# Four chained attention blocks on eight cores: a planned step order from new durations, context work in 512-column pieces, norms on VectorE, two pairs of heads per batch

## The chip, the cores and the metric

One Trainium2 chip, eight cores. Each core computes one of the eight sequences on its own, and the cores exchange nothing. The metric is the device time of the slowest core in microseconds, as the median of several executions.

## The reference

`x` is (8, 256, 128), the condition (8, 128), the context (8, 1601, 128). Four layers follow each other on one residual stream. With every LayerNorm over the last 128 elements:

```
L0: ev = softmax((ln(x) Wq)(ctx Wk)^T / sqrt(128)) (ctx Wv)      # one head
    x  = x + gate([ln(x), ev, cond]) * (routed sum of 3 experts) @ out_w
L1: x = x + gate_a * attn(mod(ln(x)))            # unit 0: 16 heads of 8, 256 keys
    x = x + attn(ln(x), ln(context))             # unit 1: 1601 keys
    x = x + gate_m * mlp(mod(ln(x)))             # MLP 0, tanh gelu, 512 wide
L2: x = x + attn(ln(x)) + t_sa                   # unit 2: 256 keys
    x = x + attn(ln(x), context, mask) + t_ca    # unit 3: 1601 keys, masked
    x = x + mlp(ln(x)) + t_mlp                   # MLP 1, gelu
L3: x = x + attn(ada_ln(x), ada_ln(context))     # unit 4: 1601 keys
attn = softmax(q k^T / sqrt(8)) v, per head, then a 128x128 projection
```

The softmax subtracts the row maximum over all keys, so the maximum of a row is computed before its first exponential.

## The kernel before

All 256 rows stay in SBUF as two halves `s` of 128 rows. A unit is one attention layer; 16 heads are 8 pairs, and a pair lies in partitions 0 to 63 and 64 to 127 of a bf16 stack (`q_stack`, `self_stack`, `k_stack`): a float32 product is made of three bf16 parts of each factor, laid out as 56 rows of a head. Eight further rows (32 to 39, `MAXROW`) carry the negated row maximum as two bf16 parts on the query side and a one on the key side, so that the scores come out of TensorE with the maximum already subtracted.

For one half of one unit the steps are:

- `max` (line 1179 and following on TensorE, L1181; `maximum` on VectorE, L1679): scores of one head against 401 keys into one of three ring banks, and VectorE reduces them. 8 pairs x 2 heads x 4 chunks are 64 per half. In units 0 and 2 `self_max` (L1191, L1685) does two heads of 256 keys at once.
- `negated` (VectorE, L1600 to L1602): the maxima of one batch of pairs are reduced, negated and split into `neg_cols`.
- `neg` (TensorE transpose L1197, ScalarE L1442 twice): they are written into rows 32 to 39 of `q_stack` for the pairs of the batch.
- `scores` (L1208) and the exponential (L1449): a turn of four pieces (a pair by 128 keys), 128x1024 into one of two `st` buffers, and then into one of two `probs` buffers.
- `values` (L1229): the turn times `vx`, sums in four groups of 32 partitions of the bank `ob`. A half of a context unit has 26 turns, a half of units 0 and 2 has 4.
- `take` (L1455): the sums of a batch go to `o_sums` once its last turn is summed.
- `spread` (L1241, L1712, L1713), `o_turn` (L1248, L1458), `project` (L1255), the residual and the next norm (L1723, then `norm`, L1508 and following): together with the MLP (`hidden` L1262 and L1464, `mlp_out` L905) and `turn`, `query`, `stack` of the next unit they are the chain that a half goes through between two units.

A batch is `BP` pairs, and there are `BATCHES` of them: 4 and 2 here. So a scores turn needs the maxima of four pairs.

Beside this runs the context work: `ctx_turn` (transposes L923, copies L1301), `ctx_keys` (L932, two ScalarE copies at L1301 per piece), `ctx_split` on GpSimd (L869 to L871), stores and the load of the stack through HBM by SyncE (L769, L792), and `ctx_values` (L940, copies L1309 and L1311). They work in turns of 1024 columns (`TURN`), two per pass.

The norm's inverse root is a guess by bit shift (L1503, L1504) and three Newton steps. For the (block, half) pairs in `ON_POOL` the Newton steps, the normed rows and the bias are done by GpSimd (L883, L884, L723, L728), the rest by VectorE.

The order of all steps is computed when the program is built, by `plan()`: a greedy list scheduler with a cost per step (`COST`), which takes the step that can start first. All engines walk the same list `STEPS` and issue their part of each step, so the list sets the order in every engine's queue. `extras` are context steps with a step after which they may come and a turn by which they are due; `extra` places one in a gap of TensorE.

```
ON_POOL = ((3, 0), (4, 0), (6, 0), (6, 1), (7, 0), (7, 1))
BATCHES, BP = 2, 4
def pieces(u, n):            # which (batch, pair, key tile) turn n holds
    for k in range(PIECES * n, PIECES * (n + 1)):
        b, rest = divmod(k, BP * TILES[u])
        found.append((b, rest % BP, rest // BP))
```

## Time and profile before

| | us |
|---|---|
| median of 3 runs | 517.0 (513.01 to 517.08) |
| the profiled execution, its own time | 515.73 |
| span of its slowest core (core 3), first to last instruction | 513.9 |
| spans of the eight cores | 507.4 to 513.9 |
| mean granted TensorE clock of core 3 | 0.838 |

The page and every row below are of core 3. The 1.8 us between the span and the execution's time are outside of any instruction. The profiled execution is 1.3 us faster than the median.

### The profile page before, as it was taken

What the parts mean: (1) busy time and instruction counts of PE and PEld (TensorE: products, weight loads), DVE (VectorE), ACT (ScalarE), POOL (GpSimd) and SP (SyncE); (2) the same over time, 40 slices, a digit from 0 to 9 for tenths busy, and PEclk for the clock granted to TensorE, in tenths of its full rate; (3) what the DMA queues carried; (4) which work ended last, traced back from release to release, by engine and by line L of the source; (5) the groups of instructions that cost most, each with busy time, mean ns of one, the idle gap of its engine ahead of it and who ended that gap; (6) DMA issues with size and microseconds to landing.
All of it is one profiled execution on the core that took longest, in us unless ns stands there. A gap on an engine that the chain in (4) does not pass through costs nothing.

```text
span 513.9 us, 13672 instructions; the slowest of 8 cores (507.4 to 513.9 us)
## 1 busy us (share of the span) xinstructions
PE 424.0 (83%) x5522; PEld 264.7 (51%) x5522; DVE 306.3 (60%) x802; ACT 289.1 (56%) x406; POOL 91.2 (18%) x135
## 2 busy tenths in 40 slices
PE   1779959687899889877657789998897989889986
PEld 1468746366145446555643542544564646546643
DVE  2571366625979586620248479867853694679910
ACT  2311345564048676876536621767676737758785
POOL 2920524870000072200000000003422002200000
PEclk9988779578659897989767955989997986979989
DMA  7983000466000056400000000002470000000000
GB/s 216 309 272 87 0 1 2 96 158 197 0 1 3 1 134 167 153 3 1 1 0 2 2 1 0 3 3 66 129 254 5 4 1 1 3 1 3 8 3 8
DMA packets 9152, 29.56 MB, mean 58 GB/s; under 512 B 1010, under 2 KB 2035, under 8 KB 8580
## 3 DMA queue, kind: packets, MB, share of 16 engines
q1 hardware_dynamic: 9092, 28.69, 19.6%
q8 instruction: 47, 0.77, 0.6%
q14 instruction: 13, 0.11, 0.1%
HBM read 21.12 MB, written 9.20 MB: 59 GB/s over the span
## 4 chain that ended last, share of the span: by engine, by line
PE 59%; DVE 17%; ACT 15%; issue 7%; DMA 1%; SPq 1%; ACTq 0%
PE banks L1229 16%; DVE chunk_max L1679 10%; PE banks L1181 9%; PE st L1208 8%; ACT probs L1449 6%; PE st L905 4%; PE st L940 3%; ACT q_stack L1442 2%; PE banks L1241 2%; PE st L932 2%; PE st L1063 2%; PE banks L1047 1%; PE banks L1144 1%; PE banks L905 1%; DMA columns<-in_columns 1%
## 5 line engine op out<-in xcount | busy, mean ns | idle before, releaser
L1679 DVE TENSOR_REDUCE chunk_max<-banks 128x1 f32<-128x401 f32 (+1 forms) x384 | 195.3, 566 | 53.3 <-PE banks L1181 50.3
L1449 ACT ACTIVATE probs<-st 128x1024 f32<-128x1024 f32 x172 | 172.7, 1023 | 48.3 <-PE st L1208 45.3
L1229 PE MATMUL banks<-probs,v_ones 128*16 128x128 f32 (+1 forms) x2752 | 119.0, 296 | 11.8 <-ACT probs L1449 10.1
L1181 PE MATMUL banks<-k_stack,q_stack 64*128 64x401 bf16 (+1 forms) x384 | 116.5, 379 | 14.1 <-DVE chunk_max L1679 9.0
L1229 PEld LDWEIGHTS banks<-probs,v_ones 128*16 128x16 f32 (+1 forms) x2752 | 63.9, 101 | 45.2 <-ACT probs L1449 26.6
L1208 PE MATMUL st<-q_stack,k_stack 64*128 64x128 bf16 (+1 forms) x1248 | 72.8, 232 | 4.7 <-ACT q_stack L1442 3.0
L1181 PEld LDWEIGHTS banks<-k_stack,q_stack 64*128 64x128 bf16 x384 | 30.7, 97 | 74.6 <-issue 71.4
L1208 PEld LDWEIGHTS st<-q_stack,k_stack 64*128 64x128 bf16 (+1 forms) x1248 | 49.9, 101 | 23.6 <-issue 15.7
L869 POOL TENSOR_TENSOR kf<-kf,k_parts 128x401 f32<-128x401 f32 (+1 forms) x12 | 11.4, 948 | 210.0 <-ACT k_parts L1301 210.0
L1442 ACT ACTIVATE q_stack<-banks 8x512 bf16<-8x512 bf16 x40 | 23.6, 589 | 44.0 <-PE banks L1197 43.4
L1712 DVE RECIPROCAL den_inv<-banks 128x16 f32<-128x16 f32 x10 | 2.6, 257 | 47.9 <-PE banks L1241 47.9
L905 PE MATMUL st<-parts,const_bits 128*128 128x128 bf16 x336 | 26.0, 244 | 5.5 <-DVE parts L1707 3.7
L1685 DVE TENSOR_REDUCE chunk_max<-banks 128x2 f32<-128x512 f32 x32 | 20.6, 684 | 12.4 <-PE banks L1191 12.3
L905 PEld LDWEIGHTS st<-parts,const_bits 128*128 128x128 bf16 x336 | 23.7, 112 | 8.2 <-DVE parts L1707 5.3
L883 POOL TENSOR_SCALAR root<-rstd,root 128x1 f32<-128x1 f32 x18 | 6.1, 341 | 80.5 <-DVE rstd L1504 79.3
L1191 PE MATMUL banks<-self_stack,q_stack 64*128 64x256 bf16 x64 | 12.2, 334 | 5.5 <-DVE chunk_max L1685 3.0
L1723 DVE TENSOR_TENSOR x<-x,banks 128x128 f32<-128x128 f32 x12 | 3.4, 286 | 22.3 <-PE banks L905 12.4
L940 PE MATMUL st<-main_weights,ctxT 128*128 128x128 f32 (+1 forms) x78 | 15.5, 380 | 0.0
L835 POOL TENSOR_SCALAR k_parts<-ctx_rows,ctx_mv,ctx_rstd 128x128 f32<-128x128 f32 (+1 forms) x13 | 10.3, 811 | 29.0 <-DVE ctx_rstd L1541 29.0
L940 PEld LDWEIGHTS st<-main_weights,ctxT 128*128 128x128 f32 (+1 forms) x78 | 14.5, 283 | 1.2 <-ACT probs L1449 0.4
L1241 PE MATMUL banks<-const,o_sums 128*128 128x36 f32 x80 | 11.1, 286 | 4.3 <-ACT o_sums L1455 3.9
L1705 DVE TENSOR_TENSOR whole<-whole,parts 128x128 f32<-128x128 f32 x14 | 4.1, 289 | 16.8 <-ACT parts L1408 16.8
(211 smaller groups left out, 461.4 us busy)
## 6 DMA issues: line engine op xcount, KB each, us to landing
k_stack<-stack_image SPq DMA_DIRECT2D x6, 1601.0 KB, 11.6
stack_image<-k_parts SPq DMA_DIRECT2D x18, 400.2 KB, 5.8
main_weights<-in_weights_main SPq DMA_DIRECT2D x1, 2304.0 KB, 23.2
stack_image<-in_fixed_rows SPq DMA_DIRECT2D x8, 200.1 KB
const_bits<-in_const_bits SPq DMA_DIRECT2D x1, 1568.0 KB, 27.2
k_stack<-in_weights_proto SPq DMA_DIRECT2D x1, 1408.0 KB, 11.9
k_stack<-in_weights_sequence SPq DMA_DIRECT2D x1, 1284.5 KB, 16.0
ctx_rows<-in_ctx_rows SPq DMA_DIRECT2D x1, 832.0 KB, 8.3
```

Of the source, the lines that this page charges most:

```text
L869: link(pool.tensor_tensor(kf[:, at], kf[:, at], k_parts[:, 0, at], ALU.subtract))
L905: ins = pe.matmul(dst, lhs, rhs, start=(n == 0), stop=(n == len(pairs) - 1), skip_group_check=True)
L940: ins = pe.matmul(buf[0:r, at:at + D], src[:, 128 * t:128 * t + r], weight, start=True, stop=True, skip_group_check=True)
L1181: pe.matmul(free_bank(step)[:, 0:n], q_stack[head, pair, half(s)], stack(u)[head, pair, c * MXW:c * MXW + n], start=True, stop=True).then_ ...
L1191: ins = pe.matmul(buf[:, k * T:(k + 1) * T], q_stack[head, pair, half(s)], stack(u)[head, pair, 0:T], start=True, stop=True, skip_group_ch ...
L1208: ins = pe.matmul(buf[0:r, at:at + QH], stack(u)[head, BP * b + i, t * 128:t * 128 + r], q_stack[head, BP * b + i, half(s)], start=True, s ...
L1229: ins = pe.matmul(ob[32 * k:32 * k + VW, (at % 2) * T + par * QH:(at % 2) * T + (par + 1) * QH], vx[VALUES_OF[u]][0:r, t, head, :], probs[ ...
L1241: ins = pe.matmul(heads[:, b, par], o_sums[:, b, half(par)], pick[:, par], start=True, stop=True, skip_group_check=True)
L1442: ins = act.activation(q_stack[at, BP * b:BP * (b + 1), half(s)], buf[at, 0:QH].unsqueeze(1).to_broadcast([MAXROWS, BP, QH]), ACT.Copy)
L1449: act.activation(p, buf, ACT.Exp, scale=SCALE8).then_inc(st_read, 1)
L1679: dve.tensor_reduce(chunk_max[:, i, par, c:c + 1], buf[:, 0:min(MXW, NC - c * MXW)], AX.X, ALU.max).then_inc(ring_read["dve"], 1)
L1685: dve.tensor_reduce(chunk_max[:, 2 * i:2 * i + 2, par, 0], buf.rearrange("p (k n) -> p k n", k=2), AX.X, ALU.max).then_inc(ring_read["dve" ...
```

## The change

- `BATCHES, BP = 4, 2`: a batch has two pairs. `negated`, `neg` and `take` come four times per half in place of twice, each `neg` writes 8x256 in place of 8x512, and `spread` has 8 products of 18 columns in place of 4 of 36.
- Context work in pieces of 512 columns (`CTXW`): four pieces per pass in place of two.
- `ON_POOL = ()`: all norms wholly on VectorE. The guess takes one VectorE instruction less.
- The one-rows of the self keys come from one more K=1 product per pair (`max_rows`, `ones_row`), so that `self_stack` is two steps of four pairs with one ScalarE copy each, in place of one step with four ScalarE copies with a bias.
- `gelu_set` and `exp_set`: a dummy activation on ScalarE after the last `take` of unit 1 and after `hidden` of MLP 0's second half, to load the table there.
- The planner has other costs, a cost by part for context steps, a model of table loads, other due points for `extras`, and it places an extra in a gap only if ScalarE has room too. The key pieces of unit 3 may now come from the start of unit 1, those of unit 4 in unit 2, and the value pieces of unit 4 at the start of unit 3.

```diff
-BATCHES, BP = 2, 4
+BATCHES, BP = 4, 2
+CTXW = 512
-TURNS_OF_CTX = -(-CT * 128 // TURN)
+TURNS_OF_CTX = -(-CT * 128 // CTXW)
-ON_POOL = ((3, 0), (4, 0), (6, 0), (6, 1), (7, 0), (7, 1))
+ON_POOL = ()
...
-    "max": (0.13, ("DVE", 0.52)), "self_max": (0.16, ("DVE", 0.66)), "negated": (None, ("DVE", 0.62)),
+    "max": (0.15, ("DVE", 0.51)), "self_max": (0.21, ("DVE", 0.66)), "negated": (None, ("DVE", 0.66)),
...
-NEEDED_AHEAD = 2
+NEEDED_AHEAD = 4
...
-    extras += [(("ctx_ratio",), ("take", 1, 0, 0), (1, 0, 8))]
-    extras += [(("ctx_keys", 3, c), ("take", 1, 0, 0), (1, 0, 12 + 5 * c)) for c in range(TURNS_OF_CTX)]
+    extras += [(("ctx_keys", 3, c), None, (1, 0, 8 + 4 * c)) for c in range(TURNS_OF_CTX)]
...
-    extras += [(("ctx_keys", 4, c), ("take", 2, *last), (3, 0, 15 + 5 * c)) for c in range(TURNS_OF_CTX)]
+    extras += [(("ctx_keys", 4, c), None, (3, 0, 8 + 4 * c)) for c in range(TURNS_OF_CTX)]
...
-            if extra(gap=first[1] - busy["PE"] + 0.3):
+            gap, act_free = first[1] - busy["PE"] + GAP_OVER, first[1] + cost_of(first[2])[0] + DRAIN + ACT_OVER
+            if first[2][0] in ("max", "self_max"):
+                gap, act_free = max(gap, busy["DVE"] - busy["PE"] - 0.2), act_free + 3.0
+            if extra(gap=gap, act_free=act_free):
...
+            if (u, s, n) == (1, HALVES - 1, TURNS[u] - 1):
+                emit(("gelu_set",))
...
+                    products = [(to_stack[:, kind, pair, part, :], parts[:, kind, step[2], part, :]) for part in range(3)]
+                    if kind:
+                        products += [(max_rows[:, n, :], ones_row)]
...
-                for j in range(GP):
-
-                    ins = act.activation(dst[:, j], buf[:, j], ACT.Identity, bias=const[:, CONST_MAX + j:CONST_MAX + j + 1])
+                act.activation(self_stack[:, GP * g:GP * (g + 1), half(s)], buf, ACT.Copy).then_inc(st_read, 1)
...
+            def gelu_set(step):
+                act.activation(set_wanted[:], col("cond_1024"), ACT.Gelu_apprx_tanh)
+
+            def exp_set(step):
+                act.activation(set_wanted[:], col("cond_1024"), ACT.Exp)
...
-                link(dve.tensor_scalar(a.bitcast(I32), v.bitcast(I32), 1, None, ALU.logical_shift_right))
-                return dve.tensor_scalar(y.bitcast(I32), a.bitcast(I32), -1.0, float(0x5f3759df), ALU.mult, ALU.add)
+                return dve.tensor_scalar(y.bitcast(I32), v.bitcast(I32), -0.5, float(0x5f3759df), ALU.mult, ALU.add)
```

What the new order is shows in the queues. On TensorE, at the start of unit 1, the queue before has all maxima of four pairs and then the first transpose of negated maxima (L1181 max, L1197 `neg`, L905 the query stack):

```order
L905 MATMUL st<-parts,const_bits 128x128 x24
L1181 MATMUL banks<-k_stack,q_stack 128x401 x6
L1181 MATMUL banks<-k_stack,q_stack 128x398 x2
L1181 MATMUL banks<-k_stack,q_stack 128x401 x6
L1181 MATMUL banks<-k_stack,q_stack 128x398 x2
L1181 MATMUL banks<-k_stack,q_stack 128x401 x6
L1181 MATMUL banks<-k_stack,q_stack 128x398 x2
L1181 MATMUL banks<-k_stack,q_stack 128x401 x6
L1181 MATMUL banks<-k_stack,q_stack 128x398 x2
L1181 MATMUL banks<-k_stack,q_stack 128x401 x3
L1197 MATMUL banks<-const_bits,neg_cols 128x128
L1181 MATMUL banks<-k_stack,q_stack 128x401 x3
```

Of the changed kernel, the same place (L1205 is the max, L1221 `neg`, L955 the keys of unit 3, L930 the query stack of the second half):

```order
L930 MATMUL st<-parts,const_bits 128x128 x24
L1205 MATMUL banks<-k_stack,q_stack 128x398 x2
L1205 MATMUL banks<-k_stack,q_stack 128x401
L955 MATMUL st<-ctxT,main_weights 128x512
L1205 MATMUL banks<-k_stack,q_stack 128x401 x2
L955 MATMUL st<-ctxT,main_weights 128x512
L1205 MATMUL banks<-k_stack,q_stack 128x401 x3
L955 MATMUL st<-ctxT,main_weights 128x512
L1205 MATMUL banks<-k_stack,q_stack 128x398 x2
L955 MATMUL st<-ctxT,main_weights 128x65
L1205 MATMUL banks<-k_stack,q_stack 128x401 x3
L1221 MATMUL banks<-const_bits,neg_cols 128x128
```

Six maxima stand ahead of this stretch, in front of and between the query and value products. From the first maximum to the first scores turn of unit 1 there were 38 maxima and now there are 23; the same two numbers hold for unit 3. The key pieces of unit 3 stand among them; before they stood between scores turns of unit 1. At the other end, 13 scores turns of unit 1 and 14 of unit 4 stood behind the unit's last maximum, and now 10 and 11 do.

On VectorE, at the end of unit 3, the queue before has the last maxima of unit 3, `negated` (L1600 to L1602), the split of unit 4's first query (L1705 to L1707) and then the maxima of unit 4:

```order
L1679 TENSOR_REDUCE chunk_max<-banks 128x1 x4
L1600 TENSOR_REDUCE neg_max<-chunk_max 128x8
L1601 CAST neg_cols<-neg_max 128x4x2
L1602 TENSOR_TENSOR neg_cols<-neg_max,neg_cols 128x4x2
L1705 TENSOR_TENSOR whole<-whole,parts 128x128
L1706 CAST parts<-whole 128x128
L1707 TENSOR_TENSOR parts<-whole,parts 128x128
L1679 TENSOR_REDUCE chunk_max<-banks 128x1 x30
```

Of the changed kernel (L1628 to L1630 are `negated`, L1733 to L1735 the split, L1707 the maxima):

```order
L1707 TENSOR_REDUCE chunk_max<-banks 128x1
L1628 TENSOR_REDUCE neg_max<-chunk_max 128x4
L1629 CAST neg_cols<-neg_max 128x2x2
L1630 TENSOR_TENSOR neg_cols<-neg_max,neg_cols 128x2x2
L1707 TENSOR_REDUCE chunk_max<-banks 128x1 x2
L1733 TENSOR_TENSOR whole<-whole,parts 128x128
L1734 CAST parts<-whole 128x128
L1735 TENSOR_TENSOR parts<-whole,parts 128x128
L1707 TENSOR_REDUCE chunk_max<-banks 128x1 x14
L1628 TENSOR_REDUCE neg_max<-chunk_max 128x4
L1629 CAST neg_cols<-neg_max 128x2x2
L1630 TENSOR_TENSOR neg_cols<-neg_max,neg_cols 128x2x2
```

The split of unit 4's query now stands 14 maxima and one `negated` ahead of unit 3's end, and unit 4's maxima follow at once.

## Rows read from the trace of the kernel before

**Rows 1.** The page: busy time, share and instructions of each engine

```profile
PE 424.0 (83%) x5522; PEld 264.7 (51%) x5522; DVE 306.3 (60%) x802; ACT 289.1 (56%) x406; POOL 91.2 (18%) x135
```

**Rows 2.** Busy time by stretch: from, to, length, each engine, clock, DMA share, GB/s

```profile
117.60:128.50 10.90, 7.93 (x70) 6.61 (x69) 5.15 (x25) 4.79 (x13) 0.00 (x0) 0.84 0.57 184
128.50:147.80 19.30, 16.60 (x48) 4.39 (x49) 18.91 (x41) 1.47 (x3) 0.00 (x0) 0.61 0.00 0
147.80:224.10 76.30, 68.41 (x1112) 40.42 (x1108) 53.11 (x122) 55.41 (x71) 15.44 (x28) 0.90 0.29 78
224.10:241.20 17.10, 14.66 (x320) 9.01 (x320) 0.00 (x0) 13.54 (x16) 0.00 (x0) 0.90 0.01 2
241.20:268.30 27.10, 17.74 (x120) 15.64 (x120) 8.20 (x38) 10.88 (x24) 0.00 (x0) 0.69 0.00 1
268.30:291.50 23.20, 17.02 (x244) 10.05 (x242) 15.78 (x45) 15.77 (x23) 0.00 (x0) 0.85 0.01 2
291.50:305.40 13.90, 11.27 (x68) 7.12 (x67) 9.10 (x32) 4.92 (x11) 0.00 (x0) 0.55 0.01 1
305.40:320.90 15.50, 14.05 (x41) 3.70 (x42) 15.11 (x33) 1.42 (x4) 0.00 (x0) 0.50 0.00 0
320.90:492.40 171.50, 154.28 (x2556) 94.15 (x2552) 124.03 (x281) 120.10 (x146) 21.57 (x44) 0.90 0.12 36
390.50:402.10 11.60, 9.41 (x126) 6.78 (x119) 1.66 (x6) 7.34 (x13) 0.58 (x2) 0.71 0.01 2
474.70:492.40 17.70, 16.65 (x341) 10.84 (x341) 14.66 (x33) 14.65 (x17) 0.00 (x0) 1.00 0.03 7
492.40:509.80 17.40, 14.54 (x320) 9.07 (x320) 0.02 (x1) 13.54 (x15) 0.00 (x0) 0.90 0.01 3
```

**Rows 3.** The timeline, TensorE: a turn at full clock, then one at half clock

```profile
465.27 0.63 PE L1229 MATMUL banks<-probs,v_ones 128*16 128x128 f32 x16
466.01 0.39 PE L1208 MATMUL st<-q_stack,k_stack 64*128 64x128 bf16 x8
...
322.15 1.05 PE L1229 MATMUL banks<-probs,v_ones 128*16 128x128 f32 x16
```

**Rows 4.** The costliest groups: busy us, mean ns, idle before and its releaser

```profile
L1442 ACT ACTIVATE q_stack<-banks 8x512 bf16<-8x512 bf16 x40 | 23.6, 589 | 44.0 <-PE banks L1197 43.4
L940 PE MATMUL st<-main_weights,ctxT 128*128 128x128 f32 (+1 forms) x78 | 15.5, 380 | 0.0
L1241 PE MATMUL banks<-const,o_sums 128*128 128x36 f32 x80 | 11.1, 286 | 4.3 <-ACT o_sums L1455 3.9
L932 PE MATMUL st<-ctxT,main_weights 128*128 128x512 f32 (+1 forms) x24 | 10.8, 584 | 0.0
L1455 ACT ACTIVATE o_sums<-banks 128x256 f32<-128x256 f32 x20 | 7.7, 385 | 9.0 <-PE banks L1229 8.8
L1197 PE MATMUL banks<-const_bits,neg_cols 128*128 128x128 bf16 x20 | 4.8, 240 | 6.7 <-DVE chunk_max L1685 2.3 <-DVE neg_cols L1602 2.2 <-DVE chunk_max L1679 2.1
L1464 ACT ACT_TABLE_LOAD x4 | 5.1, 1283 | 0.1
```

**Rows 5.** The timeline, VectorE: maxima of the lead-in; `negated`; Newton steps to the bias

```profile
128.47 6.83 DVE L1679 TENSOR_REDUCE chunk_max<-banks 128x1 f32<-128x401 f32 x14 [1.88 <-PE banks L1181]
270.85 0.17 DVE L1600 TENSOR_REDUCE neg_max<-chunk_max 128x8 f32<-128x8 f32 x1
271.27 0.20 DVE L1602 TENSOR_TENSOR neg_cols<-neg_max,neg_cols 128x8 bf16<-128x8 f32 x1
...
245.02 0.22 DVE L1517 SCALAR_TENSOR_TENSOR root<-rstd,root 128x1 f32<-128x1 f32 x1
246.75 0.29 DVE L728 TENSOR_TENSOR x<-x,biases 128x128 f32<-128x128 f32 x1
```

**Rows 6.** The timeline: a small VectorE operation while GpSimd works

```profile
86.49 2.87 POOL L852 MEMSET v_ones<- 128x3328 f32 x1
87.29 2.11 DVE L1601 CAST neg_cols<-neg_max 128x8 bf16<-128x8 f32 x1
```

114 lines of the change are left out of this document (66 added, 48 removed).

## The prediction

> **What bounds the kernel now.** I read the page first: TensorE is busy for 83% of the span, VectorE 60%, ScalarE 56% [rows 1]. Shares over the whole span mix stages with different limits, so the busy times by stretch come second, cut at the maxima, exponentials and takes of each unit [rows 2]. Four kinds of stretch show.
>
> - A lead-in of maxima alone: 128.5 to 147.8 (unit 1) and 305.4 to 320.9 (unit 3). VectorE is full (18.91 of 19.3, 15.11 of 15.5), ScalarE idle (1.47, 1.42), the granted clock falls to 0.61 and 0.50.
> - Mixed stretches with maxima, scores and values: 147.8 to 224.1 and 320.9 to 492.4, 247.8 us together. TensorE is busy for 68.41 + 154.28 = 222.7 us, 90%; VectorE for 53.11 + 124.03 = 177.1, 71%; ScalarE for 175.5, 71%. TensorE binds there. The cleanest part, 474.7 to 492.4, has TensorE at 16.65 of 17.7 (94%) and VectorE at 83%. The worst is 390.5 to 402.1: unit 3's maxima are over, unit 4's first query isn't there, VectorE does 1.66 us of work in 11.6.
> - Tails without maxima: 224.1 to 241.2 and 492.4 to 509.8, VectorE at 0.
> - The chain between units 1 and 2 (241.2 to 268.3) and the short units.
>
> The turn itself, third, in the timeline: values 0.63 us and scores 0.39 us at full clock, values 1.05 at half [rows 3].
>
> **The change part by part**, against the profiled execution's 515.7 us (span 513.9 and 1.8 around it); the median of the runs is 517.0.
>
> *Lead-ins.* From the first maximum to the first scores turn there are 23 maxima in place of 38, in units 1 and 3. 14 maxima took 6.83 us [rows 5], 0.488 each, so 15 fewer are 7.3 us, twice: **-14.6**. The context pieces now in the lead-ins are TensorE's and ScalarE's, which have room. Unit 3's start is different: from 291.5 to 305.4 TensorE is busy for 11.27 of 13.9 at a clock of 0.55 [rows 2], and unit 4's value pieces (a third of the 15.5 us of L940 [rows 4], 5.2 us) go there. Hidden it costs 0, exposed 5.2; nearest is TensorE's 81% there, so I take **+3**, and **+1** for unit 1.
>
> *Mixed stretches.* I add up TensorE's work, since it binds. 13 turns of 1.02 us, less the overlap of matmuls that the timeline counts twice (about 0.95), leave 4.3 us of the clean stretch's 16.65 for its maxima (33 VectorE instructions), 0.13 each. Now: 30 maxima more, +3.9; three turns more twice (from the tails), 6 x 0.95 = +5.7; the key pieces of units 3 and 4 leave, two thirds of L932's 10.8 [rows 4], -7.2, and the value pieces of unit 4, -5.2; `spread` in four places from 8 records to 16, one being 11.1 / 10 = 1.1 us [rows 4], +4.4; 12 `neg` transposes at 0.24 [rows 4], +2.9. Sum +4.5: 227.2 us. At the 90% of before that is 252 us of time, at the clean 94% it is 242. The 11.6 us hole closes, since the split of unit 4's query now stands a batch ahead of unit 3's last maximum. That alone lifts the share above 90%; I take 93%: 244.3 us, **-3.5**. VectorE must follow: 177.1 + 30 x 0.488 + 12 more `negated` at 0.62 (from 270.85 to 271.47 [rows 5]) + 5 norms whose Newton steps and end move to it, 2.0 us each (245.02 to 247.04 [rows 5]) = 209.1 us, 86% of 244.3. That is above the 83% of the clean stretch: VectorE stands close behind TensorE, and this is the weak place of the forecast. ScalarE: the 8x256 copy of `neg` isn't in the trace; it lies between 0 and the 8x512's 589 ns, and I take the 385 ns of `take`, whose rows are 256 long too [rows 4]. Then `neg` costs 30.8 us in place of 23.6, and `take` 15.4 in place of 7.7; 15 us on an engine at 71%, hidden by TensorE. If a copy stays at 589, another 16 us are to be hidden.
>
> *Tails.* Unit 1's 13 turns took 17.1 us [rows 2], 1.32 each. Three fewer, twice: **-7.9**. The longer `spread` stands open at both ends: **+2.2**.
>
> *Into unit 1* (117.6 to 128.5). Before, all stacks of both halves stood ahead of the first maximum; now it follows the first half's. The second half's part of the chain goes behind it: 0 to 5.4, half of the 10.9 us [rows 2], less 1.1 for `spread`. The key stack's load may not be there earlier, so I stay near the lower end: **-1.5**.
>
> *Between units 1 and 2* (27.1 us). A table load of 1283 ns [rows 4] stands between `hidden`'s products and the gelu and goes behind the last `take`, where ScalarE waits for the chain; one VectorE step less in two norms; `ctx_turn` moves behind `hidden`. Against it the 16 more products of `self_stack` and a key piece at half clock. **-2.5**.
>
> *Units 0 and 2.* Unit 2 lasts 23.2 us with VectorE at 15.78 and ScalarE at 15.77 [rows 2]. Four more `negated` are 2.5 us on VectorE, four more `take`, each now behind every turn and awaited by the next, 1.5 on ScalarE; unit 4's keys add a third of L932's 10.8, 3.6 us, to TensorE, and more than that to ScalarE. Against it the first exponential comes two maxima earlier. Bounds -1.5 and +7; **+2.5**. Unit 0, which had its key pieces before, **+1.5**.
>
> *A lock.* At 87.29 a cast of 8 columns took 2.11 us and ended with GpSimd's memset, begun at 86.49 for 2.87 [rows 6]. The changed kernel has twice as many such casts, and `ctx_split` of unit 4 now runs beside unit 2's eight `negated`. The cast lost 1.9 us against the 0.20 of its neighbour at 271.27 [rows 5]. Eight `negated` that lose between 0 and 1.9 us each are 0 to 15 us; at 0.75, nearer to the lower end since that memset is long, 6 us. The Trainium skill says in "SBUF — State Buffer", "Who interferes with whom", that VectorE and GpSimd share one port pair as an exclusive lock held for a whole instruction, and that a `tensor_reduce` never takes it. By that the maxima are safe and only `negated`, splits and norms suffer; with it the sum ends 6 us higher, without it the sum stands. This case's row agrees with the lock; that norms leave GpSimd makes it rarer.
>
> **Sum**: -14.6 + 3 + 1 - 3.5 - 7.9 + 2.2 - 1.5 - 2.5 + 2.5 + 1.5 = -19.8. 515.7 - 19.8 = 495.9; I say **496.0 us**.
>
> **The rivals.**
>
> *Everything overlaps better* (chance 0.18): the share of TensorE in the mixed stretches reaches the clean 94% and the clock stays up. Of the lead-in's low clock the mixed stretch inherits a turn or more at 1.05 in place of 0.63; context products within the lead-in speak for a clock that doesn't fall, the 0.73 and 0.55 of stretches with gaps against it. 242 in place of 244.3, 4 us for the clock, and the +4 of the lead-ins at 0: -10, 486.
>
> *The lock* (0.12): the 6 us above, 502. For it the 2.11 us cast; against it that the sum has GpSimd idle in the rest of unit 2, where a `negated` took 0.62 [rows 5].
>
> *The gain stays out* (0.12): TensorE's share remains 90% (+8), unit 2 goes to its bound (+4.5), the context pieces of unit 3's start are wholly exposed (+2.2): 511, within 1% or just faster.
>
> *VectorE becomes the bound, slower* (0.08): in the mixed stretches the 209.1 us need more time than before. The place is there; the price is 209.1 / share - 244.3. At the share of before, 71%, 294.5 us: +50. It decides at 209.1 / (244.3 + 19.8) = 79%: below that the kernel is slower. I take half way, 75%: 278.8, +34.5, 530. For it: two queues that must both run at over 85% in order, three ring banks, and no row of this kernel with that but the lead-in, where VectorE has 98% and TensorE nothing else to do. Against it: TensorE was the one that held VectorE up.
>
> **How the numbers follow.** Forecast 0.50, rivals 0.18, 0.12, 0.12, 0.08. The forecast's own spread is some 8 us on each side. The range 480 to 512 leaves out half of the slower rival's cases and more, and the far end of the first; together 0.15 to 0.2. A measurement of this kernel can tell about 1% from no change, 5 us: faster than 511.8 are the forecast, the first two rivals and a quarter of the third, 0.83; within 1% most of the third and a little of the fourth, 0.10; slower 0.07.
>
> **What would show it.** Right: 7 us less from first maximum to first exponential of units 1 and 3; no VectorE hole at the end of unit 3; tails of 10 and 11 turns, about 13 us; TensorE near 93% and VectorE near 86% in the mixed stretches; unit 2 near 26 us; the copies of `neg` near 385 ns. Wrong: VectorE waiting for TensorE's maxima or TensorE waiting for ring banks; copies of `neg` still at 589; unit 2 over 30 us; casts of 0.6 us and over in a row. If the mixed stretches take more than 264 us, the forecast fails.

## The result and the profile after

| | before | after |
|---|---|---|
| median, us | 517.3 (513.0 to 527.4) | 521.4 (519.1 to 524.9) |
| profiled execution, us | 515.7 | 519.9 |
| span of its slowest core, us | 513.9 (core 3) | 518.1 (core 0) |

The ratio of after to before is 1.0092, with a 95% interval of 1.0063 to 1.012: about 1% slower. The forecast was 496.0 us, with a range of 480 to 512 and a chance of 0.07 for slower. It failed in direction and in range. In some executions the cores of one die show a lower granted clock and the time is some per cent longer: the ratios and the medians of the experiments leave those out, and only the stretches of e1 come from one.

Busy time and share of each engine in the changed kernel, to be read against [rows 1]:

```profile
PE 435.6 (84%) x5654; PEld 280.8 (54%) x5654; DVE 321.9 (62%) x895; ACT 305.4 (59%) x479; POOL 73.0 (14%) x87
```

Each of the three engines is busy for longer, TensorE by 11.6 us. Where the time went is seen by stretch, cut at the same events as [rows 2] (from, to, length, each engine's busy time, granted clock, DMA share, GB/s), core 0:

```profile
89.70:129.70 40.00, 31.71 (x279) 19.71 (x279) 20.71 (x58) 22.63 (x44) 15.16 (x20) 0.60 0.57 143
129.70:137.20 7.50, 7.10 (x49) 6.05 (x48) 4.13 (x19) 3.25 (x8) 0.00 (x0) 0.65 0.03 13
137.20:151.80 14.60, 11.71 (x77) 5.82 (x76) 12.96 (x28) 8.14 (x18) 3.54 (x5) 1.00 0.18 41
151.80:238.50 86.70, 75.67 (x1267) 45.34 (x1266) 65.25 (x164) 59.86 (x83) 15.88 (x21) 0.94 0.23 62
238.50:250.20 11.70, 9.23 (x200) 6.29 (x200) 0.00 (x0) 9.90 (x12) 0.00 (x0) 1.00 0.01 3
250.20:274.70 24.50, 19.61 (x130) 15.07 (x130) 7.92 (x37) 13.12 (x28) 0.00 (x0) 0.80 0.00 1
274.70:308.30 33.60, 28.17 (x270) 17.57 (x268) 18.76 (x57) 20.28 (x40) 9.36 (x12) 0.65 0.45 134
314.60:329.00 14.40, 11.02 (x80) 6.23 (x82) 12.57 (x30) 4.65 (x12) 0.00 (x0) 0.90 0.00 1
329.00:500.90 171.90, 155.30 (x2675) 95.79 (x2672) 139.44 (x348) 123.62 (x166) 0.00 (x0) 0.95 0.01 3
500.90:513.60 12.70, 10.12 (x226) 6.80 (x224) 0.04 (x1) 9.33 (x11) 0.00 (x0) 1.00 0.01 3
```

Set beside the same stretches of before, in the order of the program (the terms of the forecast in the third column; the start of before lasts 84.2 us, its unit 0 33.4, its lead-in of unit 3 23.3 from the first maximum, at 297.6, to the first exponential):

| stretch | before | forecast | measured |
|---|---|---|---|
| start to unit 0's first maximum | 84.2 | 0 | +5.5 |
| unit 0 | 33.4 | +1.5 | +6.6 |
| into unit 1 | 10.9 | -1.5 | -3.4 |
| the two lead-ins | 19.3, 23.3 | -10.6 | -4.7, -8.9 |
| the mixed stretches | 76.3, 171.5 | -3.5 | +10.4, +0.4 |
| the two tails | 17.1, 17.4 | -5.7 | -5.4, -4.7 |
| between units 1 and 2 | 27.1 | -2.5 | -2.6 |
| unit 2 | 23.2 | +2.5 | +10.4 |
| into unit 3, and the end | 6.1, 4.1 | 0 | +0.2, +0.4 |
| sum | | -19.8 | +4.2 |

So what was to get shorter got shorter, by 29.7 us, more than was forecast. The rest grew by 33.9: the start, units 0 and 2, and the mixed stretches of units 1, 3 and 4, that is, the stretches in which maxima, scores and values run side by side.

Three places in the trace show how. The first is the stack of the self keys: TensorE's weight loads in the changed kernel (start, length, engine, line, count, idle before), at half clock:

```profile
72.25 0.26 PEld L930 LDWEIGHTS st<-parts,const_bits 128*128 128x128 bf16 x2
72.70 0.10 PEld L930 LDWEIGHTS st<-const_bits 1*128 1x128 bf16 x1 [0.20 <-issue]
72.92 0.23 PEld L930 LDWEIGHTS st<-parts,const_bits 128*128 128x128 bf16 x3
73.35 0.10 PEld L930 LDWEIGHTS st<-const_bits 1*128 1x128 bf16 x1 [0.20 <-issue]
```

and the matmuls of experiment e1, core 1, where the one-row products have 128 rows, two at half clock and two at full:

```profile
70.55 0.53 PE L930 MATMUL st<-parts,const_bits 128*128 128x128 bf16 x3
70.97 0.53 PE L930 MATMUL st<-parts,const_bits 128*128 128x128 bf16 x3
...
72.23 0.33 PE L930 MATMUL st<-parts,const_bits 128*128 128x128 bf16 x3
72.45 0.33 PE L930 MATMUL st<-parts,const_bits 128*128 128x128 bf16 x3
```

A group of three products and a one-row product starts every 0.65 us (72.70 to 73.35), where four products of 128 rows take 0.42 at the same clock. At full clock it is 0.43 (80.92 to 81.35) for 0.22. The weight load of the one-row product waits 0.20 us and starts with its matmul (72.70 and 72.71), while in the run of products without a one-row one that follows, the loads start at 77.82 and the matmuls at 78.04.

The second is `spread`, in unit 2 of the changed kernel, then in unit 2 of experiment e2, which is the changed kernel with four pairs per batch:

```profile
295.41 3.60 PE L1265 MATMUL banks<-const,o_sums 128*128 128x18 f32 x16
305.12 3.13 PE L1265 MATMUL banks<-const,o_sums 128*128 128x18 f32 x16 [0.49 <-ACT o_sums L1483]
299.05 0.26 DVE L1740 RECIPROCAL den_inv<-banks 128x16 f32<-128x16 f32 x1 [5.47 <-PE banks L1265]
```

```profile
289.94 1.08 PE L1265 MATMUL banks<-const,o_sums 128*128 128x36 f32 x8 [0.50 <-ACT o_sums L1483]
```

and in the changed kernel once more, at the end of unit 1, at full clock:

```profile
248.23 1.96 PE L1265 MATMUL banks<-const,o_sums 128*128 128x18 f32 x16 [0.50 <-ACT o_sums L1483]
```

Halving the columns hardly makes a record shorter (1.96 / 16 = 0.12 us for 1.08 / 8 = 0.135), and at half clock the 16 take 3.6 us. In units 0 and 2 the clock is mostly half (0.60 and 0.65 in the rows above). VectorE stands idle for 5.47 us ahead of the reciprocal, and the last 3.6 of them are these products.

The third, the groups of the batch steps (busy, mean ns, idle and what ended it), against [rows 4]:

```profile
L1464 ACT ACTIVATE q_stack<-banks 8x256 bf16<-8x256 bf16 x80 | 30.1, 376 | 11.8 <-PE banks L1221 10.4
L1265 PE MATMUL banks<-const,o_sums 128*128 128x18 f32 x160 | 25.7, 308 | 2.0 <-ACT o_sums L1483 2.0
L1483 ACT ACTIVATE o_sums<-banks 128x256 f32<-128x256 f32 x40 | 15.3, 383 | 18.0 <-PE banks L1253 17.9
L1629 DVE CAST neg_cols<-neg_max 128x4 bf16<-128x4 f32 x40 | 10.5, 263 | 1.4
```

The copies of `neg` take 376 ns, where 385 was assumed. `spread` takes 25.7 us where before took 11.1. The casts take 263 ns on average, 0.17 or 0.18 us each where GpSimd is idle.

### The profile page after: what moved, and what is told of

Same layout as the page of the kernel before. It is cut to its first block, busy times and chain, and to the rows that moved or that the text cites. A ratio compares the mean times of both kernels' runs of the same rounds, so it can differ in the third digit from the quotient of the medians.

```text
span 518.1 us, 14127 instructions; the slowest of 8 cores (513.4 to 518.1 us)
## 1 busy us (share of the span) xinstructions
PE 435.6 (84%) x5654; PEld 280.8 (54%) x5654; DVE 321.9 (62%) x895; ACT 305.4 (59%) x479; POOL 73.0 (14%) x87
## 3 DMA queue, kind: packets, MB, share of 16 engines
q1 hardware_dynamic: 9092, 28.83, 20.1%
## 4 chain that ended last, share of the span: by engine, by line
PE 66%; DVE 18%; ACT 8%; issue 5%; DMA 1%; SPq 1%; ACTq 0%
PE banks L1253 17%; DVE chunk_max L1707 11%; PE banks L1205 10%; PE st L930 7%; PE st L1232 6%; PE banks L1265 5%; ACT probs L1471 5%; PE st L962 2%; PE banks L930 2%; PE st L1085 2%; PE banks L1166 2%; PE banks L1215 2%; PE banks L1069 1%; DVE chunk_max L1713 1%; PE st L955 1%
## 5 line engine op out<-in xcount | busy, mean ns | idle before, releaser
L1707 DVE TENSOR_REDUCE chunk_max<-banks 128x1 f32<-128x401 f32 (+1 forms) x384 | 195.1, 566 | 37.8 <-PE banks L1205 35.7
L1471 ACT ACTIVATE probs<-st 128x1024 f32<-128x1024 f32 x172 | 172.4, 1024 | 52.6 <-PE st L1232 49.8
L1205 PE MATMUL banks<-k_stack,q_stack 64*128 64x401 bf16 (+1 forms) x384 | 99.5, 345 | 25.8 <-DVE chunk_max L1707 18.4
L1253 PEld LDWEIGHTS banks<-probs,v_ones 128*16 128x16 f32 (+1 forms) x2752 | 64.0, 100 | 39.3 <-ACT probs L1471 15.2
L1205 PEld LDWEIGHTS banks<-k_stack,q_stack 64*128 64x128 bf16 x384 | 29.2, 93 | 75.8 <-issue 71.0
L1232 PE MATMUL st<-q_stack,k_stack 64*128 64x128 bf16 (+1 forms) x1248 | 70.0, 223 | 0.2 <-ACT q_stack L1464 0.2
L1464 ACT ACTIVATE q_stack<-banks 8x256 bf16<-8x256 bf16 x80 | 30.1, 376 | 11.8 <-PE banks L1221 10.4
L930 PE MATMUL st<-parts,const_bits 128*128 128x128 bf16 x336 | 32.2, 249 | 0.7 <-ACT probs L1471 0.6
L1713 DVE TENSOR_REDUCE chunk_max<-banks 128x2 f32<-128x512 f32 x32 | 22.0, 689 | 13.5 <-PE banks L1215 13.2
L930 PEld LDWEIGHTS st<-parts,const_bits 128*128 128x128 bf16 x336 | 24.2, 112 | 7.0 <-issue 2.0
L1265 PE MATMUL banks<-const,o_sums 128*128 128x18 f32 x160 | 25.7, 308 | 2.0 <-ACT o_sums L1483 2.0
L1265 PEld LDWEIGHTS banks<-const,o_sums 128*128 128x128 f32 x160 | 24.6, 243 | 4.6 <-ACT o_sums L1483 3.8
L1483 ACT ACTIVATE o_sums<-banks 128x256 f32<-128x256 f32 x40 | 15.3, 383 | 18.0 <-PE banks L1253 17.9
L1221 PE MATMUL banks<-const_bits,neg_cols 128*128 128x128 bf16 x40 | 9.7, 243 | 13.4 <-DVE neg_cols L1630 10.2
L1221 PEld LDWEIGHTS banks<-const_bits,neg_cols 128*128 128x128 bf16 x40 | 4.0, 99 | 22.9 <-DVE neg_cols L1630 17.7
L1451 ACT ACTIVATE q_stack<-st 128x512 bf16<-128x512 f32 x16 | 9.6, 597 | 9.0 <-PE st L930 8.9
L1215 PE MATMUL banks<-self_stack,q_stack 64*128 64x256 bf16 x64 | 14.2, 356 | 0.1
L860 POOL TENSOR_SCALAR k_parts<-ctx_rows,ctx_mv,ctx_rstd 128x128 f32<-128x128 f32 (+1 forms) x13 | 10.3, 821 | 26.7 <-DVE ctx_rstd L1569 26.7
```

The costliest lines, as they stand in the source:

```text
L930: ins = pe.matmul(dst, lhs, rhs, start=(n == 0), stop=(n == len(pairs) - 1), skip_group_check=True)
L1205: pe.matmul(free_bank(step)[:, 0:n], q_stack[head, pair, half(s)], stack(u)[head, pair, c * MXW:c * MXW + n], start=True, stop=True).then_ ...
L1215: ins = pe.matmul(buf[:, k * T:(k + 1) * T], q_stack[head, pair, half(s)], stack(u)[head, pair, 0:T], start=True, stop=True, skip_group_ch ...
L1221: pe.transpose(free_bank(step).bitcast(BF16)[:, 0:QH], neg_cols[:], identb).then_inc(ring_full, 1)
L1232: ins = pe.matmul(buf[0:r, at:at + QH], stack(u)[head, BP * b + i, t * 128:t * 128 + r], q_stack[head, BP * b + i, half(s)], start=True, s ...
L1253: ins = pe.matmul(ob[32 * k:32 * k + VW, (at % 2) * T + par * QH:(at % 2) * T + (par + 1) * QH], vx[VALUES_OF[u]][0:r, t, head, :], probs[ ...
```

## The experiments

The table gives the stretches of each kernel in us, as medians over the eight cores of its profiled execution, cut at the first VectorE maximum of a unit, its first exponential and the reciprocal in its last `spread`. "Rest" is everything from a context unit's first exponential on, mixed stretch and tail together; for units 3 and 4 it runs through both.

| kernel | start | unit 0 | lead-in 1 | rest 1 | units 1-2 | unit 2 | lead-in 3 | rest 3-4 | median | ratio |
|---|---|---|---|---|---|---|---|---|---|---|
| before | 82.3 | 33.4 | 19.4 | 92.9 | 26.7 | 23.4 | 23.0 | 186.7 | 517.3 | 1 |
| after | 89.6 | 38.2 | 14.6 | 97.7 | 23.9 | 33.5 | 14.4 | 184.6 | 521.4 | 1.0092 |
| e1 | 84.4 | 38.1 | 15.1 | 96.6 | 22.5 | 33.6 | 14.4 | 184.7 | 513.8 | 0.9926 |
| e2 | 89.1 | 31.1 | 20.1 | 89.2 | 23.4 | 24.6 | 21.8 | 172.6 | 499.9 | 0.9672 |
| e3 | 84.0 | 31.1 | 20.1 | 87.4 | 21.5 | 25.2 | 21.9 | 172.9 | 490.7 | 0.9496 |
| e4 | 83.5 | 38.9 | 15.0 | 100.2 | 26.7 | 30.5 | 15.6 | 189.8 | 525.3 | 1.016 |
| e5 | 84.3 | 31.0 | 13.6 | 95.2 | 22.5 | 25.3 | 13.7 | 185.1 | 500.3 | 0.9679 |
| e6 | 84.9 | 38.1 | 23.1 | 85.6 | 21.1 | 33.5 | 22.2 | 172.4 | 507.9 | 0.9831 |
| e7 | 84.5 | 31.1 | 20.1 | 82.9 | 22.0 | 25.6 | 22.2 | 172.2 | 489.2 | 0.9466 |
| e8 | 84.5 | 31.1 | 19.5 | 91.8 | 23.0 | 23.2 | 26.1 | 172.0 | 500.3 | 0.9679 |
| e9 | 83.6 | 34.2 | 19.6 | 90.2 | 20.5 | 26.3 | 21.6 | 176.4 | 504.0 | 0.9744 |
| e10 | 85.1 | 31.0 | 13.2 | 100.9 | 22.5 | 22.8 | 13.1 | 206.6 | 525.0 | 1.0118 |
| e11 | 83.9 | 31.1 | 20.1 | 87.2 | 24.3 | 27.0 | 21.4 | 171.8 | 493.9 | 0.9542 |
| e12 | 84.5 | 32.6 | 20.2 | 86.2 | 21.3 | 27.0 | 23.2 | 174.1 | 497.6 | 0.9619 |
| e13 | 84.0 | 31.1 | 22.2 | 96.7 | 22.4 | 23.6 | 23.4 | 195.8 | 526.6 | 1.0191 |
| e14 | 84.8 | 31.0 | 13.7 | 96.6 | 22.4 | 24.4 | 13.7 | 189.8 | 507.2 | 0.9809 |
| e15 | 83.8 | 30.9 | 20.0 | 89.1 | 21.1 | 25.2 | 21.9 | 175.6 | 497.0 | 0.9618 |
| e17 | 89.6 | 38.2 | 12.8 | 95.6 | 23.8 | 33.5 | 12.3 | 170.8 | 500.1 | 0.9662 |
| e18 | 84.0 | 33.4 | 14.2 | 86.8 | 26.8 | 23.4 | 18.0 | 176.1 | 489.5 | 0.9469 |

Differences in us between experiments are differences of these ratios times 517. Most intervals of the ratios are 0.003 to 0.004 on each side; that of e3 is 0.9465 to 0.9527. Wider ones are named. e6 to e9, e11 to e13 and e15 are edits of e3; of longer edits only the lines that matter are shown.

**e1, one-row products over 128 rows.** The constant rows are read over all 128 partitions, of which only the first is not zero, so that the same products have 128 rows like their neighbours.

```diff
-        max_rows = bits[0:1, CONST_BF16 - (GP + 1) * D:]
+        max_rows = bits[:, CONST_BF16 - (GP + 1) * D:]
```

> The changed kernel, but the product that adds the one-rows to the self keys reads all 128 partitions of its constants (rows 1 to 127 are zero) instead of one partition. Same number of products, same order, same result. Theory A (the change of the stationary operand's height, 128 rows to 1 row and back, stops weight loads from running ahead and costs about 0.2 us each time; two self units of 16 such products): the self_stack stage of unit 0, 72 to 85 us in the profile, gets 4 to 5 us shorter, unit 2's 2 to 4, the kernel 6 to 8 us faster than the changed one, near 514. Theory B (the added products cost only their own 0.07 to 0.1 us, the loss is in the batches): within 1 us of the changed kernel, near 521.

Measured: 513.8 us, ratio 0.9926 (0.9878 to 0.9974). The start falls from 89.6 to 84.4 us and the stretch between units 1 and 2 from 23.9 to 22.5; no other stretch falls by more than 1.1 us. The one-row form costs 8.6 us by the ratios, with some 3 us of uncertainty, and it is the form and not the number of products, which is unchanged. Theory A holds, though between the units the gain is under the 2 to 4 us that it had for unit 2. Not all of it is the wait itself: 16 groups at 0.21 to 0.23 us each make 3.5 of the start's 5.2 us, and from 72.3 to 77.4 us the granted clock is 0.50 on seven cores of the changed kernel (0.74 on the eighth), where the cores of e1 have 0.74 to 1.00.

**e2, four pairs; e3, both.** e2 is the changed kernel with the batches of before, e3 has e1's edit as well.

```diff
-BATCHES, BP = 4, 2
+BATCHES, BP = 2, 4
```

> The changed kernel with four pairs per batch again (BATCHES, BP = 2, 4), all else as changed; the planner makes a new order for it. Theory A (batches of two pairs lose in units 0 and 2, 17 us longer together than before, of which spread's 16 records at 3.6 us in place of 1.1 and serial take/values steps are most, and win 7 us in each of the two lead-ins and 4 in the tail): units 0 and 2 get 10 to 13 us shorter, lead-ins 14 us longer, tails 7 longer: within 1% of the changed kernel, 518 to 527. Theory B (the batches are the whole loss): 10 us or more faster than the changed kernel, 510. Theory C (the batches are the one gain in the change): 535 or more.

> Both edits: one-row products over 128 partitions and four pairs per batch. If the effects are independent, the difference to e2 is that of e1 to the changed kernel (6 to 8 us by theory A of e1, 0 to 1 by B).

Measured: e2 499.9 us, ratio 0.9672; e3 490.7 us, ratio 0.9496. That is theory B for e2, at twice its size. From e2 to e3 the one-row form costs 9.1 us, as from the changed kernel to e1. The batches of two pairs alone cost 22 us within this change, and the rest of the change, without them and without the one-row form, gains 26 us. Of e2, unit 0, the lead-in of unit 1, unit 2, the lead-in of unit 3 and its mixed stretch, core 2:

```profile
89.90:121.00 31.10, 23.91 (x268) 14.62 (x267) 20.72 (x45) 20.15 (x33) 15.07 (x20) 0.82 0.40 92
133.50:153.60 20.10, 17.56 (x57) 5.25 (x58) 19.27 (x42) 4.48 (x10) 15.03 (x20) 0.68 0.45 122
266.50:291.10 24.60, 19.59 (x250) 11.09 (x248) 16.89 (x45) 17.47 (x28) 9.35 (x12) 0.86 0.43 103
298.00:320.20 22.20, 18.91 (x96) 7.90 (x98) 20.21 (x45) 5.32 (x12) 0.00 (x0) 0.73 0.15 60
320.20:474.40 154.20, 142.83 (x2489) 87.38 (x2484) 128.87 (x309) 113.61 (x136) 0.00 (x0) 0.94 0.01 3
```

Unit 2 has 28 ScalarE instructions in place of 40 and the clock is 0.86 in place of 0.65. TensorE has 20 fewer matmuls there, yet is busy for 8.6 us less: the clock and the long `spread` are a large part of that.

**e4, two pairs in the kernel before.**

```diff
-BATCHES, BP = 2, 4
+BATCHES, BP = 4, 2
```

> The kernel before with two pairs per batch (BATCHES, BP = 4, 2) and nothing else; its planner orders it with the old costs. Theory A (the batches by themselves are about even): 512 to 522. Theory B (batches lose whatever the order): 525 or more. Theory C (batches gain and the rest of the change loses it): 508 or less. In units 0 and 2 the spread of 16 records is to take over 3 us where the clock is at half, near 2 at full.

Measured: 525.3 us, ratio 1.016, at the edge of theory B. Under the old planner too, two pairs shorten the lead-ins (by 4.4 and 7.4 us) and lengthen units 0 and 2 (by 5.5 and 7.1) and the rest (by 7.3 and 3.1). So the loss comes with the batches under either planner, but not its size: 8 us here, 22 within the change.

**e5 and e6, two pairs in one kind of unit.** A batch size per unit in e3: two pairs in the context units alone (e5), or in units 0 and 2 alone (e6).

```diff
-BATCHES, BP = 2, 4
+BPS = (4, 2, 4, 2, 2)      # e6: (2, 4, 2, 4, 4)
+BATCHES = [PAIRS // bp for bp in BPS]
```

> e3 (one-rows over 128 rows, four pairs everywhere) with two pairs per batch in the context units 1, 3 and 4 alone; units 0 and 2 keep four. Theory: by stage, two pairs win 13 us in the lead-ins of units 1 and 3 and lose 8 + 12 us between their first exponential and their last spread, so the context units lose about 7 us in all: 498 us, ratio to before 0.963. Rival: all of the 24 us between e1 and e3 come from units 0 and 2, and the context units at least break even: 485 to 491 us, ratio 0.94 to 0.95.

> The complement: e3 with two pairs per batch in units 0 and 2 alone. Theory: units 0 and 2 each last 9 us longer (a serial chain of maximum, negated, transpose, copy, scores, exponential, values, take for each batch, with eight links in place of four), 509 us, ratio 0.985. Rival (the loss sits in the context units' mixed stretches): below 497 us, ratio under 0.96.

Measured: e5 500.3 us, ratio 0.9679; e6 507.9 us, ratio 0.9831. Both theories hold, with 9 us for the context units and 17 for units 0 and 2. The two add up to more than the 22 us of both together; each has some 2.4 us of uncertainty. In e5 the lead-ins are 6.5 and 8.2 us shorter than e3's, and the rest is 7.8 and 12.2 longer: 14.7 won and 20.0 lost, a loss of 5.3 us by these medians where the ratios give 9. In e6 unit 0 is 7.0 and unit 2 8.3 us longer.

**e7, norms on GpSimd again.**

```diff
-ON_POOL = ()
+ON_POOL = ((3, 0), (4, 0), (6, 0), (6, 1), (7, 0), (7, 1))
```

> e3 with six of the norms back on GpSimd, as before. Theory: norms on VectorE alone are part of the 25 us that the rest of the change gains; a norm on GpSimd takes some us longer in a chain that a half waits for, two of them in the chain between units 1 and 2 (block 3) and in block 4: 494 to 497 us, ratio 0.955 to 0.960. Rival: VectorE is the busier engine with the norms on it, and the place of the norm makes no difference: 491 us, ratio 0.95.

Measured: 489.2 us, ratio 0.9466 (0.9429 to 0.9503), which overlaps e3's. With four pairs, norms on VectorE alone gain nothing: the theory falls. By median this is the fastest kernel measured here, and it beats both kernels of the case.

**e8, context pieces late.** The due points of `ctx_turn`, `ctx_split` and `ctx_ratio` go back with them.

```diff
-    extras += [(("ctx_keys", 3, c), None, (1, 0, 8 + 4 * c)) ...]
-    extras += [(("ctx_keys", 4, c), None, (3, 0, 8 + 4 * c)) ...]
+    extras += [(("ctx_keys", 3, c), ("take", 1, 0, 0), (1, 0, 12 + 3 * c)) ...]
+    extras += [(("ctx_keys", 4, c), ("take", 2, *last), (3, 0, 15 + 3 * c)) ...]
```

> e3 with the context pieces due as late as before: keys of unit 3 after unit 1's first take, keys of unit 4 after unit 2, and so none of them in the lead-in of unit 1, in unit 2 or in unit 3's lead-in ahead of its exponentials. All else as in e3. Theory: filling the lead-ins and unit 2 with TensorE work is worth most of the 25 us, since TensorE binds in the mixed stretches: a third of 10.8 us of key products twice (7.2 us) and the full-clock gain, 499 to 503 us, ratio 0.965 to 0.973. Rival: the pieces cost as much in the lead-ins as they free later: 491 us, ratio 0.95, and the gain is from the order by measured durations.

Measured: 500.3 us, ratio 0.9679: the early pieces are worth 9 us, as the theory had it. They show in the rest of unit 1 (4.4 us) and in the lead-in of unit 3 (4.2 us); unit 2 gives back 2.0.

**e9, the old durations in the planner.** `COST` of before for every step but the context pieces, with `self_stack` halved for its two steps.

```diff
-DRAIN, HOP, LOAD = 0.12, 0.06, 17.0
+DRAIN, HOP, LOAD = 0.2, 0.06, 17.0
-TABLE = 1.28
+TABLE = 0.0
-NEEDED_AHEAD = 4
+NEEDED_AHEAD = 2
```

> e3 with the durations, the drain, the table cost (0) and NEEDED_AHEAD (2) of the kernel before in the planner; the context pieces keep their new costs by part and their new due points. Theory: the measured durations make the order in the stretch from unit 3's first exponential to unit 4's last spread, where e3 has 172.9 us and the kernel before 186.7: with the old ones 5 us or more come back, 497 us and over, ratio above 0.96. Rival: that gain comes from where context pieces and unit 4's query stand, which the due points give with any durations: 491 us, ratio 0.95.

Measured: 504.0 us, ratio 0.9744 (0.9692 to 0.9796). The total is as the theory had it, 13 us more, but its place is not: 3.5 us come back in units 3 and 4, and the others in unit 0 (3.1), in the rest of unit 1 (2.8), in unit 2 (1.1) and on the way into unit 1 (1.3, not in the table). The largest single gain of e3 on before, 186.7 to 172.9 us in units 3 and 4, survives late pieces (172.0) and, but for 3.5 us, old durations: it is not tied to one of them.

**e10, a smaller margin for the maxima.** e5 with

```diff
-NEEDED_AHEAD = 4
+NEEDED_AHEAD = 1
```

> e5 (two pairs per batch in the context units only) with NEEDED_AHEAD at 1 in place of 4. A batch of two pairs lasts 13 turns in place of 26, so a margin of 4 turns pushes maxima forward for a larger part of the time. Theory: that margin is why e5's stretches after the first exponentials last 7.8 and 12.2 us longer than e3's; with a margin of 1 half of it goes, 491 us, ratio 0.95. Rival: the loss is the work of twice as many transposes, copies, takes and spreads, and the margin is without effect: 500 us, ratio 0.967.

Measured: 525.0 us, ratio 1.0118 (1.0013 to 1.0222). Both answers were wrong: the rest of units 3 and 4 gets 21.5 us longer. With two pairs a margin of one turn is far too small; what it costs with four was not measured.

**e11, without the two table steps.** `gelu_set` and `exp_set` are not emitted.

> e3 without gelu_set and exp_set, so that the loads of the tables stand again where the function is first used. Theory: one load of 1.28 us comes back into the chain between units 1 and 2: that stretch 22.8 in place of 21.5 us, the total 1 to 1.5 us more (493, ratio 0.951 to 0.953), which is under what the total can tell and is to be read from the stretch. Rival: the load was hidden anyway, the stretch stays at 21.5.

Measured: 493.9 us, ratio 0.9542 (0.9493 to 0.9592), not told apart from e3 by the total. The stretch between units 1 and 2 is 24.3 us in place of 21.5, so the load was not hidden. 2.8 us is more than one load of 1.28; the planner also makes another order without the two steps, so this is not the loads alone.

**e12, context pieces of 1024 columns.** Costs and due points are those of two pieces of 512 together.

```diff
-CTXW = 512
+CTXW = 1024
```

> e3 with context work in pieces of 1024 columns, two per pass, their costs and due points as the sums of two of e3's. Theory: pieces of half the size fit the gaps, and with the large ones a maximum or a turn waits up to 2.4 us of ScalarE: 495 to 498 us, ratio 0.957 to 0.963. Rival: the size is worth nothing, since the same products and copies fall in the same stretches: 490 to 493 us, ratio 0.95.

Measured: 497.6 us, ratio 0.9619 (0.9548 to 0.9689), 6 us more than e3. The theory's size; the stretches of the table add up to 5.0 us more than e3's, and the interval is wide.

**e13, more maxima.** For two of four pairs the first chunk is computed a second time.

```diff
-    [("max", u, s, b, i, par, c) for i in range(BP) for c in range(CHUNKS) for par in range(2)]
+    [("max", u, s, b, i, par, c) for i in range(BP) for c in range(CHUNKS + (i < 2)) for par in range(2)]
```

> e3 with one chunk of two of the four pairs computed a second time in the context units: 36 maxima per batch in place of 32, so 43 in place of 39 in a lead-in, 101 in place of 89 in unit 1's mixed stretch and 245 in place of 217 in those of units 3 and 4. The values are the same. Theory: a maximum added to a stretch where two or three stand between two scores turns already costs 0.3 to 0.5 us, since VectorE (0.567 each) sets the length of such a turn: the stretch from unit 3's first exponential to unit 4's last spread 8 to 14 us longer than e3's 172.9, unit 1's 4 to 6 longer; in all with the lead-ins (4 us) 507 to 515 us, ratio 0.98 to 0.995. Rival (the prediction's own step, TensorE binds and a maximum is 0.13): 3.6 and 1.6 us longer, 500 us, ratio 0.967.

Measured: 526.6 us, ratio 1.0191 (1.0148 to 1.0233). Against e3 the rest of unit 1 grows by 9.3 us for 12 maxima, and that of units 3 and 4 by 22.9 for 28: 0.8 us for each, above both answers and six times the 0.13 of the prediction. Some of it is the order: in two halves the planner now puts 19 maxima between two scores turns, where e3 has at most 6. One such place on VectorE, core 7:

```profile
407.41 11.56 DVE L1709 TENSOR_REDUCE chunk_max<-banks 128x1 f32<-128x401 f32 x22 [0.39 <-PE banks L1206]
```

**e14 and e15, maxima placed evenly.** A pass behind the planner, on e5 and on e3:

```diff
-STEPS = plan()
+STEPS = evened(plan())      # moves single maxima over a neighbouring scores turn while a table of turn times has a gain
```

> e5 (two pairs per batch in the context units) with a pass behind the planner that moves single maxima across a neighbouring scores turn until their counts per turn are even: where e5 has rows of 0, 4, 4, 2 and 2, 6 maxima it has 2, 3, 3, 3. No other step moves, and the lead-ins keep 23 maxima. Theory: the 8 + 12 us that two pairs lose in the mixed stretches are unevenness (turns with many maxima wait for VectorE, turns with none for ScalarE): from the median time of a turn by its number of maxima in e3's, e5's and e10's traces, some 20 us go: 480 to 485 us, ratio 0.925 to 0.94. Rival: the loss is the work of the transposes, copies and takes, which stay: 498 to 501 us, ratio 0.965.

> e3 (four pairs everywhere) with the same pass. Its counts are more even to begin with. By the same table of times some 10 us go: 481 to 485 us, ratio 0.93 to 0.94. If unevenness is not what costs, 491 us, ratio 0.95. If e14 ends at or below this one, two pairs are no loss in the context units once the maxima are even.

Measured: e14 507.2 us, ratio 0.9809; e15 497.0 us, ratio 0.9618: 6.7 and 6.3 us slower than e5 and e3, where 20 and 10 us of gain were expected. The theory of uneven placing falls. In a half without a chain beside it (unit 3's first, from scores turn to scores turn, median of the cores) the time stays the same, 36.1 us for 36.2 and 39.4 for 39.3; the table of turn times by number of maxima, on which the expectation rested, does not hold once the maxima are moved. That banks and turn buffers already smooth a turn with four maxima and one with none would explain it, but no run shows that.

**e16, the same pass on e7.**

> e7 (e3 with six norms on GpSimd) with the same pass: by the table 6 us less than e7, 483 us, ratio 0.935; if moving maxima does nothing, 489 us, ratio 0.947.

Measured: 491.2 us, ratio 0.9471 (0.9425 to 0.9516), the same as e7's 0.9466. No gain here either.

**e17 and e18, shorter maxima in after and in before.** Each maximum of a context unit reads 200 columns. It is then no true maximum, so the exponential is taken of zero times the score: all five units leave out their result, while the work of TensorE and ScalarE stays.

```diff
-    buf[:, 0:min(MXW, NC - c * MXW)]
+    buf[:, 0:200]
-    act.activation(p, buf, ACT.Exp, scale=SCALE8)
+    act.activation(p, buf, ACT.Exp, scale=0.0)
```

> The changed kernel where each maximum in the context units reads 200 columns of its bank in place of 398 or 401, with the same order and all TensorE and ScalarE work as it was; the subtracted values are then no true maxima, so the exponential is taken of zero times the score, and every probability is one: the output of all five units is left out, the work is not. Theory (VectorE shares the bound in the mixed stretches, and a maximum moved there costs its VectorE time): with some 0.2 us less per maximum the stretch from unit 3's first exponential to unit 4's last spread, 184.6 us, falls by 10 us or more, and by more than e18's does. Rival (TensorE binds, as predicted, and the loss is work and waits of the extra batches): that stretch is within 3 us of 184.6, and the lead-ins alone get shorter.

> The same edit in the kernel before: 200 columns per maximum, the exponential of zero times the score. Its stretch from unit 3's first exponential to unit 4's last spread is 186.7 us with VectorE at 71%. Theory: TensorE and waits bound it more than VectorE did, so it falls less than e17's, 3 to 8 us. If both fall by the same, the change did not move the bound.

Measured: e17 500.1 us, ratio 0.9662 (0.9601 to 0.9722); e18 489.5 us, ratio 0.9469 (0.9421 to 0.9518). A maximum falls from 566 to 360 ns. The rest of units 3 and 4 falls by 13.8 us in the changed kernel and by 10.6 in the one before: the theory's order, but e18's fall is above the 3 to 8 us that it gave. With unit 1 the sums are 15.9 and 16.7: the same. So VectorE's time is on the path in the mixed stretches of both kernels, TensorE alone never bound them, and the change moved the bound little. VectorE's busy time in the mixed stretches of e17, core 4, is 44.68 + 94.92 = 139.6 us, 65 less than after's 204.7:

```profile
148.20:235.00 86.80, 77.20 (x1209) 46.62 (x1208) 44.68 (x160) 57.20 (x79) 17.48 (x23) 0.84 0.27 66
326.90:482.60 155.70, 149.21 (x2617) 92.01 (x2616) 94.92 (x346) 120.71 (x163) 0.00 (x0) 0.93 0.01 3
```

In the lead-ins e18 wins 5.2 and 5.0 us and e17 only 1.8 and 2.1, since its lead-ins are shorter and hold TensorE work.

How closely the two engines are tied is seen in the first half of unit 3, from its first scores turn to the first of the second half, where no chain runs beside. In this order before, e18, after, e17, e3, e13, each of its slowest core:

```profile
320.90:364.50 43.60, 40.45 (x682) 22.59 (x679) 33.42 (x70) 32.12 (x36) 8.43 (x12) 0.93 0.11 31
```

```profile
307.60:347.20 39.60, 36.96 (x683) 21.06 (x679) 22.14 (x70) 32.12 (x36) 7.91 (x10) 0.97 0.14 34
```

```profile
329.00:368.30 39.30, 36.35 (x684) 21.72 (x683) 35.69 (x80) 29.99 (x37) 0.00 (x0) 0.95 0.01 3
```

```profile
326.90:362.60 35.70, 34.67 (x684) 20.73 (x683) 23.08 (x81) 29.92 (x37) 0.00 (x0) 0.95 0.01 3
```

```profile
312.80:349.30 36.50, 35.25 (x675) 21.21 (x671) 33.42 (x71) 29.01 (x31) 0.00 (x0) 0.95 0.01 3
```

```profile
323.70:365.70 42.00, 39.67 (x705) 23.68 (x701) 37.00 (x80) 29.53 (x32) 0.00 (x0) 0.91 0.01 2
```

After has VectorE at 91% and TensorE at 92%, e3 at 92% and 97%. From before to e18 nothing was taken from TensorE, but its busy time falls from 40.45 to 36.96. Some of that is the clock, 0.93 and 0.97. On four other cores of e18 it is 0.93 as well, and there 2.3 of the 3.5 us remain; core 1:

```profile
305.50:346.30 40.80, 38.16 (x684) 21.55 (x679) 22.12 (x70) 32.09 (x35) 7.90 (x10) 0.93 0.11 33
```

Over the whole kernel, the group of the maxima's matmuls, before and in e18:

```profile
L1181 PE MATMUL banks<-k_stack,q_stack 64*128 64x401 bf16 (+1 forms) x384 | 116.5, 379 | 14.1 <-DVE chunk_max L1679 9.0 <-ACT q_stack L1442 1.3 <-ACT parts L1408 0.8
```

```profile
L1181 PE MATMUL banks<-k_stack,q_stack 64*128 64x401 bf16 (+1 forms) x384 | 99.5, 376 | 9.1 <-ACT q_stack L1442 3.8 <-DVE chunk_max L1679 3.1 <-ACT parts L1408 1.0
```

The same 384 matmuls are busy for 17 us less when VectorE is faster, 9.5 of them in the mixed stretches and 7.9 in the lead-ins by medians of the cores. The mean of one stays, 379 and 376 ns: no matmul got shorter, they follow each other more closely and overlap more. So some of what reads as TensorE's work is TensorE at VectorE's pace.

## Why the prediction failed, step by step

- **What bounds the mixed stretches** ("TensorE binds there", and of the slower rival "TensorE was the one that held VectorE up"): wrong, and it stands behind the largest single miss. The share of 90% was taken as work; e18 shows that part of it was TensorE at VectorE's pace, and e17 and e18 show that VectorE's time is on the path: 16 us go with the shorter maxima in either kernel. That VectorE bound them alone is not shown either, since 65 us less of its time bought only those 16.
- **Mixed stretches, -3.5**: measured +10.8 (258.6 us in place of 244.3). The contents came near: TensorE 75.67 + 155.30 = 231.0 us for 227.2, VectorE 65.25 + 139.44 = 204.7 for 209.1. The share did not go to 93% but stayed at 89%. "30 maxima more, +3.9" is the term with the wrong price: e13 puts a maximum added there at up to 0.8 us in place of 0.13, and e5 shows that what two pairs save in the lead-ins (14.7 us) is lost behind them (20.0). VectorE stands at 79%, the very share that the prediction named as the point from which its slower rival decides; but that rival priced these stretches 34.5 us above the 244.3, and they came out 14.3 above.
- **Lead-ins, -14.6 + 3 + 1**: -13.6, with the exposed pieces too dear in the forecast. **Tails, -7.9 + 2.2**: -10.1. **Into unit 1, -1.5**: -3.4. **Between units 1 and 2, -2.5**: -2.6. That this meets the forecast is partly luck, since it is a sum of both signs, as e1 (1.4 us lost to the one-row form) and e11 (2.8 us won by the table steps) show.
- **Units 0 and 2, +1.5 and +2.5**: +6.6 and +10.4; unit 2 went beyond its upper bound of 7. e6 shows that the batches alone do it. I had priced four more `negated` and `take`, but not `spread`, which stands in these units at half clock (3.60 us for 1.08), nor the clock itself, which fell from [rows 2]'s 0.85 to 0.65 in unit 2.
- **`spread`**: +1.1 us each at full clock was near (+0.9, from 1.08 to 1.96); as said, not at half clock.
- **The start, 0**: +5.5. The one-row products were counted ("16 more products of `self_stack`") only between units 1 and 2, and as products like any other. Their form is what costs: e1 brings the start from 89.6 us to 84.4 by medians of the cores, near the 82.3 to 84.0 of before, e4 and e18.
- **The copies of `neg`**, 385 ns: 376. **The hole at the end of unit 3**: it did close; from the start of unit 3's last maximum to that of unit 4's first there were 12.2 us and are 1.1. But it closes to 1.1 us in e4 too, and there the rest of units 3 and 4 is 3.1 us longer than before: two pairs give the gain back (e5 185.1, e3 172.9).
- **The lock**: the rival's mechanism is in the trace, its price is not. Of the eight casts of `negated` in unit 2, four are longer than 0.18 us, by 0.8 us in all, where the rival had 6:

```profile
276.19 0.18 DVE L1629 CAST neg_cols<-neg_max 128x4 bf16<-128x4 f32 x1
283.12 0.35 DVE L1629 CAST neg_cols<-neg_max 128x4 bf16<-128x4 f32 x1
285.53 0.42 DVE L1629 CAST neg_cols<-neg_max 128x4 bf16<-128x4 f32 x1
```

In unit 0 they are longer: 1.12 us beside the memset, then 0.89 beside the first step of `ctx_split`, and three of 0.44. Both that are shown below end together. The kernel before loses the same 2.4 us there, in casts of 2.11 and 0.62 us.

```profile
97.32 0.94 POOL L894 TENSOR_TENSOR kf<-kf,k_parts 128x401 f32<-128x401 f32 x1 [1.75 <-ACT k_parts L1326]
97.41 0.89 DVE L1629 CAST neg_cols<-neg_max 128x4 bf16<-128x4 f32 x1
```

- **The range**: its upper end came mostly from errors within the context units. Even there the miss was only 7 us (-12.9 for -19.8); 18 us are in the start and the self-attention units, which got three short sentences. The mixed stretches stayed under the 264 us that the prediction named as the point of failure, and it failed all the same.

Not settled: how the 20 us behind the lead-ins in e5 divide between moved maxima and the work of twice as many batches. e13's price holds a bad order in two halves, and e17 gives only a quarter of a VectorE microsecond (65 us of its busy time in the mixed stretches taken away for 15.9 us of time). Nor is it settled where the 14 us come from that e3 wins in units 3 and 4.

## What to carry to other kernels

An engine at 90% beside another at 71% isn't shown to be the bound: matmuls that follow each other at another engine's pace overlap less and read as more busy time. Before work is moved from a lead-in into the steady part, price it there by an experiment that adds or thins it; both engines may be on the path, and then the move only moves the time. When a batch is halved, price every step that is paid per batch in the shortest unit and at the clock of that unit, not where most of the batches are. And take a change of many parts apart: here two parts cost 30 us and hid that the others win 26.

## What the runs showed that I had not expected

- A product with one stationary row between products with 128: its weight load waits 0.20 us, and a group takes 0.65 us in place of 0.42 at half clock, 0.43 in place of 0.22 at full. The same product with 127 rows of zeros more costs 8.6 us less over the kernel (e1).
- `spread`: 16 records with 18 moving columns take 1.96 us and 8 with 36 columns 1.08, both at full clock; at half clock the 16 take 3.60.
- The granted clock follows the order: 1.00 in the lead-in of unit 1 after, with context pieces in it, where before had 0.61 [rows 2]; and 0.65 in place of 0.85 in unit 2, though e2, with four pairs, has 0.86.
- Fewer maxima ahead of need is worse than more: with two pairs, a margin of one turn in place of four costs 21.5 us over units 3 and 4 (e10).
